# A graph network kernel: the first weighted pass builds three of eight tiles densely and gathers five, instead of two and six

### What does this kernel compute?

```python
def gcn_conv(x, src, dst, ew, W, b, n):
    h = x @ W
    deg = jax.ops.segment_sum(ew, dst, num_segments=n)
    dinv = jnp.where(deg > 0, jax.lax.rsqrt(deg), 0.0)
    norm = dinv[src] * ew * dinv[dst]
    out = jax.ops.segment_sum(h[src] * norm[:, None], dst, num_segments=n)
    return out + b
...
def features(z):
    z = prelu(gcn_conv(z, src, dst, ew, W0, b0, n), prelu_w)
    z = prelu(gcn_conv(z, src, dst, ew, W1, b1, n), prelu_w)
    return z
```

### Which lines change?

The plan of pass 3 (`dense`, `loaded`, `stored`, `counts`) has 3 dense tiles in place of 2. So `built` goes from 2 to 3 and `thin`, the gathered tiles of a chunk, from 6 to 5. `STORED` stays 2: of the three built matrices the first two go to DRAM, and pass 4 is as before, except for the offsets of semaphore values that follow from the plan.

```diff
--- before.py
+++ after.py
@@ -137,7 +137,7 @@
     GROUPS = CHUNKS // GROUP
     STORED = 2
     mixes = {}
-    for n, what in ((2, (3, 0, False, True)), (3, (2, 0, True, False)), (4, (3, STORED, False, False))):
+    for n, what in ((2, (3, 0, False, True)), (3, (3, 0, True, False)), (4, (3, STORED, False, False))):
         mixes[n] = Mix(n, *what, CHUNKS, mixes.get(n - 1))
     assert BLOCKS % BJ == 0 and CHUNKS % ROWS == 0 and CHUNKS % TURN == 0 and TURN % ROWS == 0
```

### Where does the old version spend its time?

One profiled execution on the slowest core, in us unless ns is written; L12 is line 12 of the kernel. 1 busy time (PEld: TensorE's weight loads), 2 busy tenths in 40 slices (PEclk: granted clock), 3 DMA queues, 4 the chain that ended last, 5 costly groups with the idle time before them and its releaser, 6 DMA issues.

```text
span 5536.9 us, 90214 instructions
## 1 busy us (share of the span) xinstructions
PE 4126.3 (75%) x27001; PEld 3653.6 (66%) x27001; DVE 3145.4 (57%) x10868; ACT 1655.0 (30%) x3531; POOL 3665.9 (66%) x3340
## 2 busy tenths in 40 slices
PE   3777777766665488888888578887589898688886
PEld 2655555555554377777777466666478787588886
DVE  3655555555552788888887444445454555544445
ACT  3544444444442333333333322222211111111110
POOL 0788888888882466666664476673477777277773
PEclk8777777777777688888877799999798999799998
DMA  6666666666655222222221222220343434344442
GB/s 204 129 112 112 113 121 113 113 113 112 115 84 106 59 50 49 50 51 50 51 49 37 52 53 49 50 50 23 92 142 124 142 124 142 97 142 157 145 158 84
DMA packets 407574, 529.35 MB, mean 96 GB/s; under 512 B 136751, under 2 KB 329880, under 8 KB 400568
## 3 DMA queue, kind: packets, MB, share of 16 engines
q0 software_dynamic: 199680, 220.02, 22.7%
q1 hardware_dynamic: 207544, 305.04, 17.4%
HBM read 373.76 MB, written 151.02 MB: 95 GB/s over the span
## 4 chain that ended last, share of the span: by engine, by line
PE 37%; DVE 18%; issue 16%; DMA 15%; POOL 9%; DVEq 3%; SPq 1%; ACT 1%; POOLq 0%; ACTq 0%
DMA sums<-G,idx 14%; POOL sums L731 9%; PE psC L1211 8%; PE psF L1211 8%; PE psC L1143 4%; PE psE L1197 4%; PE psD L1197 4%; DVE S L1744 3%; PE psB L1186 2%; PE psA L1186 2%; DVE G L1649 2%; DVE arena L1569 2%; DVE early L1733 1%; DVEq L490 1%; DVEq L486 1%
## 5 line engine op out<-in xcount | busy, mean ns | idle before, releaser
L706 POOL DMA_INDIRECT G<-table,idx x1664 | 1593.4, 958 | 857.7 <-issue 497.8
L731 POOL DMA_INDIRECT sums<-G,idx x832 | 1283.7, 1543 | 361.3 <-issue 197.0
L688 POOL DMA_INDIRECT G<-table,idx x832 | 785.7, 944 | 387.2 <-issue 238.8
L962 ACT COPY arena<-psA 128x600 f32<-128x600 f32 x312 | 206.0, 660 | 1222.1 <-PE psA L1186 1187.4
L1087 PE MATMUL psE<-arena,stage 128*128 128x128 f32 x832 | 211.3, 434 | 440.3 <-ACT G L882 440.3
L1087 PEld LDWEIGHTS psE<-arena,stage 128*128 128x128 f32 x832 | 181.1, 321 | 525.0 <-ACT G L882 525.0
L1211 PE MATMUL psC<-arena,stage 128*128 128x144 f32 (+1 forms) x3822 | 510.2, 293 | 0.0
L1211 PE MATMUL psF<-arena,stage 128*128 128x144 f32 (+1 forms) x3822 | 502.2, 291 | 0.0
L1211 PEld LDWEIGHTS psC<-arena,stage 128*128 128x128 f32 x3822 | 498.3, 202 | 0.0
L1493 DVE TENSOR_TENSOR arena<-psB,G 128x1024 f32<-128x1024 f32 x104 | 127.4, 1225 | 652.3 <-PE psB L1059 651.8
L1211 PEld LDWEIGHTS psF<-arena,stage 128*128 128x128 f32 x3822 | 490.7, 200 | 0.0
(11 more groups left out here) (279 smaller groups left out, 8309.3 us busy)
## 6 DMA issues: line engine op xcount, KB each, us to landing
adjacency<-arena SPq DMA_DIRECT2D x26, 2400.0 KB
arena<-adjacency SPq DMA_DIRECT2D x26, 2400.0 KB
acc<-in_src_row SPq DMA_DIRECT2D x104, 512.0 KB
arena<-in_dst_row SPq DMA_DIRECT2D x104, 512.0 KB
G<-table,idx POOLq DMA_INDIRECT x2496
sums<-G,idx POOLq DMA_INDIRECT x832
sums<-arena SPq DMA_DIRECT2D x4, 3200.0 KB, 22.3
table<-stage SPq DMA_DIRECT2D x28, 448.0 KB, 3.0
```

The source lines that it names most:

```text
L688: pool.indirect_dma_start(G[st.r][:, t * width:(t + 1) * width], None, tables[n], bass.IndirectOffsetOnAxis(ap=idx[st.r][:, t:t + 1], axis ...
L706: pool.indirect_dma_start(G[at.r][:, t * D:(t + 1) * D], None, tables[n], bass.IndirectOffsetOnAxis(ap=idx[at.r][:, t:t + 1], axis=0)).the ...
L731: pool.indirect_dma_start(sums_dram[t % SUMS], bass.IndirectOffsetOnAxis(ap=idx[st.r][:, t:t + 1], axis=0), G[st.r][:, t * D:(t + 1) * D], ...
L962: A.copy(dense_at(at.g, m.loaded + j, k % GROUP), counts_in((k * m.built + j) % 2)).then_inc(mixed["kept"], 1)
```

### How long did it take before?

| | before |
|---|---|
| median of 3 runs | 5533.91 us (5527.8 to 5550.22) |
| profiled execution | 5538.69 us, span 5536.9 us |
| TensorE (PE) busy | 4126.3 us, 75% |
| VectorE (DVE) busy | 3145.4 us, 57% |
| ScalarE (ACT) busy | 1655.0 us, 30% |
| GpSimd (POOL) busy | 3665.9 us, 66% |
| mean granted TensorE clock | 0.829 |

### What was expected?

It took GpSimd's gathers to bound pass 3 at 7.5 us a chunk, then a VectorE-TensorE chain at 6.85 + 1.30 = 8.15: 104 x 0.65 = 68 us more, perhaps a few for the clock, 5608 us, 8 in 10 between 5565 and 5655.

### What happened to the run time?

The kernel now needs 0.64% more time.

| | before | after |
|---|---|---|
| median | 5537.74 us (10 runs) | 5576.05 us (10 runs, 5569.88 to 5580.65) |
| span of the profiled execution | 5536.9 us | 5572.5 us |
| mean granted TensorE clock | 0.829 | 0.840 |

The changed kernel is slower: ratio 1.0064 to the kernel before, 95% interval 1.0052 to 1.0075, or about 38 us.

A forecast was written before the change was run, and what follows sets the result against it.

The forecast's parts named there:

- the freed gather would be worth nothing: Pass 3: GpSimd's floor falls from 7.5 to 6.25 us a chunk, worth nothing if TensorE can't follow.
- the 7.65 us of TensorE work: Pass 3, TensorE a chunk: 6.75 us busy, plus 1.20 for the third tile's products, less 0.3.
- The chain's sum: Pass 3 after the change: 6.85 us from the bf16 counts pass plus 1.30 us growth, 8.15 us a chunk.
- The chain's growth: Pass 3 chain, f32 against bf16: product 0.78, one-hot pair 0.16 and 0.10, five one-hots 0.26; 1.30 us a chunk.
- The base it was added to: Counts pass before pass 3, same schedule in bf16: 70 chunks in 480 us, 6.85 us each.
- a clock lower than before may add a few: Pass 3: a granted TensorE clock under the 0.89 shown before the change may add a few us.
- The pace before: Pass 3 before: GpSimd bounds it, 48 gathers per 60 us, 1.25 us each, six making 7.5 us a chunk.
- the 74 us forecast: Pass 3 in all: 104 x 0.65 = 68 us more, plus a few for a lower clock.
- The way to no loss: Pass 3: chain hides behind counts, clock 1.0, TensorE's work sets 7.4 us a chunk; 5525 us; within 0.5% given 0.12.

### Why was the prediction right in direction and twice too large in size?

**The cause.** The first weighted pass (pass 3, 104 chunks) went from one limit to another. Before, its six gathers a chunk, at 1.27 us each on the mean, set 7.63 us a chunk; with one of six fetches left out the old kernel fell from 5537 to 5416 us. After, GpSimd needs some 6.3 us for five (5 x 1.27) and waits, but a chunk takes 7.97 us, because VectorE and TensorE form a chain. TensorE multiplies the chunk's first built tile into its counts (the first count product); only then can VectorE make the third tile's pair of one-hots in the same buffers; behind them it makes S, the five one-hots of the gathered tiles; and TensorE needs S for the gathered sums. It waits for S 0.28 us a chunk, on top of 7.67 us in which it is busy. With S made before the third one-hot pair, the same work took 5543 us in place of 5576; with half of the first count product left out, 5532 us; with half of the third, which isn't on the chain, 5573 us. The steps of the pass account for 0.34 us x 103 = 35 us of the 35.6 between the spans of the two profiled executions.

**That the freed gather would be worth nothing: right, but the 7.65 us of TensorE work given for it holds two errors.** GpSimd's busy time fell by 103 us and the kernel got slower. The forecast had TensorE's work as 6.75 + 1.20 - 0.3 us a chunk. The 6.75 held stretches at 1.2 GHz: with one fetch left out the same products ran at a granted clock of 1.00 and kept TensorE busy 58.91 of 60 us at 6.43 us a chunk, 6.3 us. And the widening of the dense products, from 96 to 144 columns, was put at nothing. A chunk's share of twelve of them took 2.65 us to the next start with 96 columns (the kernel before with one fetch left out) and 2.94 us with 144 (the changed kernel):

```profile
4254.10 2.82 PE L1212 MATMUL psF<-arena,stage 128*128 128x96 f32 x24
4256.75 1.20 PE L1187 MATMUL psA<-early 128*128 128x300 f32 x4
```

```profile
4313.92 3.11 PE L1211 MATMUL psF<-arena,stage 128*128 128x144 f32 x24
4316.86 1.18 PE L1186 MATMUL psB<-early 128*128 128x300 f32 x4
```

The chain's sum doesn't suffer from this, as the pass it starts from has the 144 columns already. TensorE's busy time after the change, 577.65 of 600 us or 7.67 us a chunk, agrees with the 7.65 by luck.

**The chain's growth: right to 0.02 us in the sum.** It was forecast from the pass before it (pass 2, unweighted), which has this schedule in bf16, that the front of the chain would grow by 1.30 us (first product 0.78, third pair 0.26, S 0.26). An undisturbed chunk of that bf16 pass, in the timeline of the kernel before (start, duration, engine, line):

```profile
3503.02 0.42 PE L1186 MATMUL psB<-early 128*128 128x300 bf16 x2
3503.28 0.42 PE L1186 MATMUL psA<-early 128*128 128x300 bf16 x2
...
3503.48 0.42 DVE L1730 TENSOR_SCALAR early<-iota,srcf 128x128 bf16<-128x128 bf16 x1 [4.55 <-PE psB L1186]
3503.65 0.41 DVE L1733 TENSOR_SCALAR early<-iotak,key 128x600 bf16<-128x600 f16 x1
...
3504.22 1.07 DVE L1744 TENSOR_SCALAR S<-iota,dloc 128x128 f32<-128x128 f32 x5
...
3505.35 1.38 PE L1197 MATMUL psE<-S,G 128*128 128x128 f32 x10 [0.65 <-DVE S L1744]
```

And one of pass 3 after the change:

```profile
4316.86 1.18 PE L1186 MATMUL psB<-early 128*128 128x300 f32 x4
...
4317.87 1.17 PE L1186 MATMUL psA<-early 128*128 128x300 f32 x4
...
4318.07 0.41 DVE L1732 TENSOR_SCALAR early<-iota,srcf,ew 128x128 f32<-128x128 f32 x1 [3.29 <-PE psB L1186]
4318.34 0.53 DVE L1733 TENSOR_SCALAR early<-iotak,key 128x600 f32<-128x600 f16 x1
...
4318.92 1.28 PE L1186 MATMUL psB<-early 128*128 128x300 f32 x4
4319.04 1.37 DVE L1744 TENSOR_SCALAR S<-iota,dloc,ew 128x128 f32<-128x128 f32 x5
...
4320.47 1.38 PE L1197 MATMUL psE<-S,G 128*128 128x128 f32 x10 [0.27 <-DVE S L1744]
...
4321.68 3.11 PE L1211 MATMUL psF<-arena,stage 128*128 128x144 f32 x24
...
4324.63 1.17 PE L1186 MATMUL psA<-early 128*128 128x300 f32 x4
```

Read it by the starts. First product to gathered sums: 3505.35 - 3503.02 = 2.33 us in bf16, 4320.47 - 4316.86 = 3.61 us in f32, 1.28 more. The three terms are each a little off and cancel: from the first product to the third pair 0.46 and 1.21 us, 0.75 more; from the pair to S 0.74 and 0.97 us, 0.23 more; from S to the gathered sums 1.13 and 1.43 us, 0.30 more. From there to the next chunk's first product: 4324.63 - 4320.47 = 4.16 us. Together 7.77 us for an ordinary chunk. The fourth chunk of each group takes some 0.65 us more: 0.24 us because its share of the 49 dense products is 13 and not 12, and 0.42 us in its counts, since VectorE has to wait there for the group's dense products before it goes on.

The first count tile's time is also told by the starts: 0.26 us between two tiles in bf16 (3503.02 to 3503.28), 1.01 us in f32 (4316.86 to 4317.87), a factor of 3.9. The Trainium skill says under "TensorE Precision Notes" of "FP8 and Floating Point Precision" that true FP32 makes four passes through the array; the trace agrees.

**The base it was added to: 0.18 us a chunk too high, the largest part of the miss.** The forecast took the bf16 pass's mean, 480 us for 70 chunks or 6.85 us, and added 1.30 to get 8.15. Counting chunks in a stretch rounds: by the starts of its chunks the mean there is 6.82. And that mean holds stretches at the lower clock, which pass 3 no longer has after the change. Three neighbouring chunks of the bf16 pass (busy us of each engine, clock, DMA), the kernel before:

```profile
3324.84:3332.10 7.26, 5.67 (x42) 4.72 (x42) 3.28 (x17) 2.10 (x5) 5.43 (x6) 1.00 0.23 57
3332.10:3340.31 8.21, 6.91 (x40) 6.18 (x40) 3.39 (x17) 1.83 (x4) 4.71 (x5) 0.79 0.17 41
3340.31:3346.76 6.45, 5.26 (x40) 4.56 (x40) 3.36 (x18) 1.77 (x4) 4.07 (x5) 1.00 0.18 41
```

The middle one is an ordinary chunk too, and takes 8.21 us in place of 6.45; TensorE ran part of it at 1.2 GHz, and is busy 1.65 us longer in it. There are five such chunks in the 480 us. In the others the median is 6.47 us for three chunks of a group and 7.26 for the fourth, which makes 6.67 us; the mean of 6.85 is 0.18 above that. After the change pass 3 stays at 2.4 GHz but for its first few chunks, and 7.97 is what 6.67 + 1.30 gives (by the medians 7.93 us, and 7.97 with the slower first chunks). 104 x 0.18 = 19 us.

**That a clock lower than before may add a few: wrong, and counted with 6 us.** With more load the granted clock was higher, 1.00 and not 0.92 over the 600 us. The half-speed stretches before came with TensorE's waits for gathers. Here are the gathered products of a chunk without such a wait, and those behind a wait, in the kernel before:

```profile
4140.60 1.50 PE L1197 MATMUL psE<-S,G 128*128 128x128 f32 x12
...
4150.25 2.90 PE L1197 MATMUL psD<-S,G 128*128 128x128 f32 x12 [2.94 <-issue]
```

After a wait of 2.94 us the products take 2.90 us in place of 1.50. After the change those waits are gone.

**The pace before: 0.13 us a chunk too fast.** 48 gathers in a stretch of 60 us made 1.25 us each and 7.50 us for six. That is the ordinary gather, but not the mean: 474 in 600 us are 1.27 us each, 7.60 for six, and first to last the pass took 7.63 a chunk. 104 x 0.13 = 13 us that weren't left to lose.

Together, from the 74 us forecast: 74 - 19 - 6 - 13 = 36 us, against 35.6 us between the spans. The shift by the clock is read from the traces; no run held the clock fixed, so this share of the miss is argued and not shown by a run.

**The way to no loss** named TensorE's work alone at about 7.4 us a chunk, if the chain hides and the granted clock is 1.0. The clock was 1.00, but the chain didn't hide. With S made first it nearly did: TensorE was busy 577.52 of 600 us, 7.38 us of a chunk's 7.67, so the 7.4 was a good figure. The other 0.28 us were waits for a count product's one-hots, and the kernel ended level with the one before, at 5543 us and not 5525. The changed plan, in the two orders that were run, gave a loss or nothing, and no gain.

### What carries over to other kernels?

Moving work from the engine that bounds a stage to one that is 90% busy pays only if that engine's new work and its waits together stay under the old pace: here it was 7.4 us of work and 0.3 us of waits in the better order, against 7.63 us. So look for the chain that the new schedule builds, and for the order within an in-order engine that puts a late input (here the third one-hot pair) ahead of an urgent output (S). A pass with the same schedule elsewhere in the kernel was a good model here, as the chain's growth came out right to 0.02 us; but take its undisturbed beat, from the starts of one instruction a chunk, and not its mean, and ask whether its clock will be the new one's. A count of products isn't their cost: look at their widths too.

### What did the runs show of the hardware?

- TensorE at 96% busy kept the full granted clock over 600 us (1.00), while at 89% busy with waits of up to 4.5 us it had 0.92. In the old kernel with one fetch left out it was 98% busy and also at 1.00.
- A gather's cost in this pass was GpSimd's: one of 128 rows holds GpSimd 0.96 us on the mean, with 0.30 us until the next (474 in 600 us), and leaving out the fetch of one of six gave 1.16 us a chunk.
- The mean duration of a pipelined instruction is longer than its share of the time. The f32 products of 128x300 last 425 ns each, and four of them take 1.01 us in a row; five S one-hots of 363 ns take 1.37 us. The section "Back-to-back issue gap" of the Trainium skill's "TensorE: Matmul & The Clock Gate" says of a stream of weight loads and matmuls that the spacing of the matmuls is set by both together, pipelined. The trace agrees that they overlap: 0.25 us apart at 425 ns each.
- Dense f32 products took 2.94 us for twelve of 144 columns and 2.65 us for twelve of 96, both at a granted clock of 1.00: half as many columns again cost 11% more.
